# A vision tower with routed experts: order of the first loads, weight splitting, spreads of the values and the experts' first weights

**Profiler page.** The page is one execution under the profiler, slowest core; times in us unless marked ns, Lnnn a source line. Parts: engine busy times, 40 slices in busy tenths (PEclk is TensorE's granted clock), DMA queues, the critical chain, the costliest instruction groups (busy, mean ns, idle before and its releaser), DMA issues.

```text
span 911.0 us, 20636 instructions
## 1 busy us (share of the span) xinstructions
PE 830.6 (91%) x6131; PEld 753.8 (83%) x6132; DVE 523.2 (57%) x1435; ACT 349.9 (38%) x942; POOL 533.5 (59%) x510
## 2 busy tenths in 40 slices
PE   5779999999999999999763599999999999999986
PEld 4668998999989999998653499999999999999952
DVE  1456667777677776775654554545545554545527
ACT  1434565656656566654444211111121111112115
POOL 2354565666665766655565698644647377784151
PEclk8889999999999999999895699999999999999998
DMA  6111222222222222212253634314140134443137
GB/s 206 44 46 52 57 76 66 67 66 78 66 72 65 67 78 61 76 51 84 71 175 103 200 145 156 145 39 150 35 153 26 35 126 156 138 152 93 58 92 248
DMA packets 61654, 88.23 MB, mean 97 GB/s; under 512 B 19477, under 2 KB 49482, under 8 KB 60852
## 3 DMA queue, kind: packets, MB, share of 16 engines
q1 hardware_dynamic: 47904, 41.26, 16.1%
q0 software_dynamic: 11216, 45.02, 14.6%
q10 hardware_dynamic: 2500, 1.52, 0.6%
HBM read 51.27 MB, written 22.80 MB: 81 GB/s over the span
## 4 chain that ended last, share of the span: by engine, by line
PE 79%; SPq 5%; issue 5%; DMA 4%; DVE 3%; POOL 3%; ACT 1%; ACTq 0%; POOLq 0%; DVEq 0%
PE L L788 7%; PE X L1294 5%; PE Y L813 4%; PE X L1295 4%; PE X L1296 4%; SPq L300 4%; PE L L1296 4%; PE L L1295 4%; PE L L1294 4%; PE X L813 4%; PE L L1318 4%; PE L L765 4%; PE Y L1295 3%; PE Y L1294 3%; PE Y L1296 3%
## 5 line engine op out<-in xcount | busy, mean ns | idle before, releaser
L1224 DVE CAST act_high<-L 128x512 fp32r<-128x512 f32 x86 | 53.7, 624 | 167.0 <-PE L L1318 167.0
L1069 POOL TENSOR_TENSOR w_high<-raw,nil 128x5376 fp32r<-128x5376 f32 x7 | 64.0, 9148 | 76.3 <-PE L L1296 76.3
L363 POOL TENSOR_TENSOR ot_low<-work,ot_high 128x216 fp32r<-128x216 f32 x44 | 24.9, 566 | 126.5 <-ACT ot_high L493 126.5
L1294 PE MATMUL L<-w_high,act_high 128*128 x301 | 92.0, 306 | 0.0
L352 POOL TENSOR_TENSOR work<-work 108x768 f32<-108x768 f32 x44 | 69.2, 1574 | 37.5 <-DMA work<-work 36.3
L1296 PE MATMUL L<-w_high,act_low 128*128 x301 | 85.4, 284 | 0.0
L788 PE MATMUL L<-work 128*128 128x108 f32 x616 | 81.1, 285 | 4.4 <-ACT xt_high L463 3.0
L1295 PE MATMUL L<-w_low,act_high 128*128 x301 | 85.0, 283 | 0.0
L1071 POOL TENSOR_TENSOR w_low<-raw,w_high 128x5376 fp32r<-128x5376 f32 x7 | 82.8, 11824 | 0.5
L788 PEld LDWEIGHTS L<-work 128*128 128x128 f32 x616 | 75.5, 199 | 8.6 <-ACT xt_high L463 6.2
L1145 ACT ACTIVATE sg<-Y 128x384 f32<-128x384 f32 x43 | 21.1, 491 | 148.4 <-PE Y L1296 148.4
(11 more groups left out here) (229 smaller groups left out, 2396.4 us busy)
## 6 DMA issues: line engine op xcount, KB each, us to landing
raw<-in_expert_w POOLq DMA_DIRECT2D x6, 2688.0 KB, 9.1
work<-work SPq DMA_DIRECT2D x396, 36.0 KB
work<-in_patches SPq DMA_DIRECT2D x22, 324.0 KB, 3.1
xa<-expert_rows_in SPq DMA_DIRECT2D x43, 128.0 KB, 2.1
raw<-in_expert_w POOLq DMA_DIRECT2D x8, 672.0 KB, 5.9
yt<-expert_rows_out POOLq DMA_DIRECT2D x42, 128.0 KB, 2.4
raw<-token_rows_out POOLq DMA_DIRECT2D x18, 256.0 KB, 4.6
expert_rows_out<-rr SPq DMA_DIRECT2D x22, 128.0 KB, 1.7
```

The lines of the kernel that those rows point to most:

```text
L1069: P.tensor_tensor(h, raw[e % RAW][:], nil[:].to_broadcast([128, EXPERT_COLS]), ALU.add).then_inc(high_part, 1)
L1224: V.tensor_copy(high, src).then_inc(high_done, 1)
L1294: T.matmul(ps, x[0], w_high, start=start, stop=False)
```

**Timings so far.**

| what | value |
|---|---|
| median of three runs | 912.65 us |
| the profiled execution's own time | 912.74 us |
| its span in the profile | 911.0 us |
| PE busy, whole span | 830.6 us (91%) |
| PE busy in 0 to 12, 12 to 24, 24 to 36 us | 5.08, 8.93, 7.68 us |
| PE busy in 36 to 60, 60 to 100 us | 18.89, 36.94 us |
| PE busy in 100 to 380 us (loop) | 274.40 us |
| PE busy in 400 to 430, 430 to 460 us | 27.35, 22.27 us |

**Task.**

```python
x = patches(images) @ W.T + b + pos_embd        # 64 images, 36 tokens each, 256 channels
x = layernorm(x + attention_a(x))               # 16 heads, a window of 64, exp taken twice
y = x + causal_attention_b(rmsnorm(x, ln1_w))   # rope, 16 query heads, 8 key heads
n = rmsnorm(y, ln2_w)
p, i = top_k(softmax(n @ router_w), 2)          # 8 experts, 2 of them for each token
moe = sum(p / sum(p) * (silu(n @ gate[i]) * (n @ up[i])) @ down[i])
out = layernorm(x + y + moe)
```

**Modification.** The first patches, the patch weights and the first constants are issued ahead; SyncE waits for these constants before it issues the second patches and the eight large later weights, and ScalarE issues the fifteen small later constants without such a wait. Two of the five weights (`tokw`, `wv[0]`) are split in step 0. In steps 2, 3, 21, 22 and 23 SyncE issues five of a layer's nine spreads and ScalarE four; the last group (one image) has three spreads in place of nine, two and one. The weights of the first two experts are two transfers of 2.7 MB, which GpSimd issues in step 24 in front of its subtraction.

```diff
 LOOP_END = GROUPS - 2
-PIECES = 4
-PIECE = EXPERT_COLS // PIECES
-WEIGHT_PIECES = {}
-for i, at in enumerate((0, 1, 2, 2, 3, 3, 4, 4)):
-    WEIGHT_PIECES.setdefault(LOOP_END + at, []).append((i // PIECES, i % PIECES))
-assert PIECE * PIECES == EXPERT_COLS
+SHARED_STEPS = (2, 3, GROUPS - 1, GROUPS, GROUPS + 1)
...
                   (eio[:], expert_iota), (base_row[:], base_rows)]
-        late_consts = [(wo[0], a_wo), (win[0:ROWS], window), (wqk[1], b_wqk), (wv[1], b_wv), (ln1c[:], ln1),
-                       (cosT, rope_cos), (sinT, rope_sin), (hm4b, headmask4b), (rotm, rotate), (wo[1], b_wo), (cau[0:ROWS], causal),
-                       (ln2w[0:ROWS], ln2), (routw, router), (rb[:], region_base),
+        late_weights = [(wo[0], a_wo), (wqk[1], b_wqk), (wv[1], b_wv), (cosT, rope_cos), (sinT, rope_sin), (rotm, rotate),
+                        (wo[1], b_wo), (ln2w[0:ROWS], ln2)]
+        late_consts = [(win[0:ROWS], window), (ln1c[:], ln1), (hm4b, headmask4b), (cau[0:ROWS], causal),
+                       (routw, router), (rb[:], region_base),
                        (thr[:], thresholds), (tid[:], tile_ids), (bef[:], before), (cstep[:], col_step),
...
                 if s == 1:
-                    eng.wait_ge(late_loaded, 16 * len(late_consts))
+                    eng.wait_ge(late_loaded, 16 * len(late_weights + late_consts))
                 body(s, s % 2, s)
...
+        def spread_v(eng, l, step, lag, eng_is_sync=True):
+            images = LAST_ROWS // SEQ if step == GROUPS - 1 + lag else IPG
+            places = [(h, b) for h in range(3) for b in range(images)]
+            half = -(-len(places) // 2) if shared(step) else len(places)
+            for h, b in places[:half] if eng_is_sync else places[half:]:
+                eng.dma_start(vrep[l][SEQ * h:SEQ * (h + 1), b], vs[l][SEQ * b:SEQ * (b + 1)]).then_inc(AB[l]["vrep"], 16)
+        def shared(step):
+            return step in SHARED_STEPS
+        def spreads(n):
+            return 144 * n if not isinstance(n, int) or n < GROUPS else 144 * (GROUPS - 1) + 48 * (LAST_ROWS // SEQ)
...
             sp.dma_start(pat[0], patches[:, 0:1].rearrange("p o (t r) -> p (o t) r", r=ROWS)).then_inc(pat_loaded[0], 16)
-            sp.dma_start(tokw, tok_w).then_inc(tokw_loaded, 16)
-            sp.dma_start(pat[1], patches[:, 1:2].rearrange("p o (t r) -> p (o t) r", r=ROWS)).then_inc(pat_loaded[1], 16)
             for dst, src in consts[0::2]:
                 sp.dma_start(dst, src).then_inc(consts_loaded, 16)
-            for dst, src in late_consts[0::2]:
+            sp.wait_ge(consts_loaded, 16 * len(consts))
+            sp.dma_start(pat[1], patches[:, 1:2].rearrange("p o (t r) -> p (o t) r", r=ROWS)).then_inc(pat_loaded[1], 16)
+            for dst, src in late_weights:
                 sp.dma_start(dst, src).then_inc(late_loaded, 16)
-            def spread_v(l):
-                for h in range(3):
-                    for b in range(IPG):
-                        sp.dma_start(vrep[l][SEQ * h:SEQ * (h + 1), b],
-                                     vs[l][SEQ * b:SEQ * (b + 1)]).then_inc(AB[l]["vrep"], 16)
...
                         sp.wait_ge(AB[0]["vx"], s)
-                    spread_v(0)
+                    spread_v(sp, 0, step, 0)
                 if live(step, 2):
...
                         sp.wait_ge(AB[1]["vx"], before_it)
-                    spread_v(1)
+                    spread_v(sp, 1, step, 2)
                 if live(step, 4):
...
-                pool.wait_ge(AB[l]["vrep"], 144 * n)
+                pool.wait_ge(AB[l]["vrep"], spreads(n))
                 if past(n - 1):
...
+            def low_weights(first, end):
+                for i in range(first, end):
+                    w, w_parts = to_split[i]
+                    pool.wait_ge(pat_high, i + 1)
+                    P.tensor_tensor(w_parts[1][:], w, w_parts[0][:], ALU.subtract).then_inc(pat_low, 1)
...
                     expand_v(1, s - 2)
+                if step == GROUPS + 2:
+                    pool.wait_ge(AB[0]["v"], 3)
+                    pool.wait_ge(AB[1]["v"], 1)
+                    pool.wait_ge(AB[0]["y"], 2)
+                    pool.wait_ge(pat_low, len(to_split))
+                    for e in range(RAW):
+                        pool.dma_start(raw[e][:], expert_w[:, e]).then_inc(expert_loaded[e], 16)
                 if live(step, 0):
                     low_x(0, s + 1)
+                if step == 0:
+                    pool.wait_ge(tokw_loaded, 16)
+                    low_weights(0, 2)
                 if live(step, 3):
...
                 if step == 1:
-                    pool.wait_ge(tokw_loaded, 16)
-                    for i, (w, w_parts) in enumerate(to_split):
-                        pool.wait_ge(pat_high, i + 1)
-                        P.tensor_tensor(w_parts[1][:], w, w_parts[0][:], ALU.subtract).then_inc(pat_low, 1)
+                    low_weights(2, len(to_split))
                 if step is None or EMBED_FIRST <= step + 2 < GROUPS:
...
                                     ALU.subtract).then_inc(pat_low, 1)
-                if step == LOOP_END:
-                    pool.wait_ge(AB[0]["v"], 3)
-                    pool.wait_ge(AB[1]["v"], 1)
-                    pool.wait_ge(AB[0]["y"], 2)
-                    pool.wait_ge(pat_low, len(to_split))
-                for e, piece in WEIGHT_PIECES.get(step, ()):
-                    col = slice(piece * PIECE, (piece + 1) * PIECE)
-                    pool.dma_start(raw[e][:, col], expert_w[:, e, col]).then_inc(expert_loaded[e], 16)
                 if step is not None and step >= LOOP_END:
...
         def attention_act(act):
+            act.dma_start(tokw, tok_w).then_inc(tokw_loaded, 16)
             for dst, src in consts[1::2]:
                 act.dma_start(dst, src).then_inc(consts_loaded, 16)
-            for dst, src in late_consts[1::2]:
+            for dst, src in late_consts:
                 act.dma_start(dst, src).then_inc(late_loaded, 16)
...
                     A.activation(vs[0][0:ROWS], Lb[0][0:ROWS, 0:DIM], ACT.Copy).then_inc(AB[0]["vs"], 1)
+                    if shared(step):
+                        act.wait_ge(AB[0]["vs"], s + 1)
+                        if past(s):
+                            act.wait_ge(AB[0]["vx"], s)
+                        spread_v(act, 0, step, 0, False)
                 if live(step, 4):
...
                     A.activation(vs[1][0:ROWS], Lb[2][0:ROWS, 0:DIM], ACT.Copy).then_inc(AB[1]["vs"], 1)
+                    if shared(step):
+                        act.wait_ge(AB[1]["vs"], s - 1)
+                        if past(s - 2):
+                            act.wait_ge(AB[1]["vx"], s - 2)
+                        spread_v(act, 1, step, 2, False)
                 if live(step, 4):
...
                     copy_ot(0, Lb[0], s)
+                if step == 0:
+                    act.wait_ge(tokw_loaded, 16)
                 if step == 1:
                     act.wait_ge(ln_folded, 2 * KT)
-                    for w, w_parts in to_split:
-                        A.activation(w_parts[0][:], w, ACT.Copy).then_inc(pat_high, 1)
+                for w, w_parts in {0: to_split[:2], 1: to_split[2:]}.get(step, ()):
+                    A.activation(w_parts[0][:], w, ACT.Copy).then_inc(pat_high, 1)
                 if step is None or EMBED_FIRST <= step + 2 < GROUPS:
...
                     h, l = (x[:, e % RING * EXPERT_COLS:(e % RING + 1) * EXPERT_COLS] for x in (high, low_))
-                    pool.wait_ge(expert_loaded[e % RAW], 16 * (e // RAW + PIECES))
+                    pool.wait_ge(expert_loaded[e % RAW], 16 * (e // RAW + 1))
                     if e >= RING:
...
                 attention_act(act)
-                act.wait_ge(expert_loaded[0], 16 * PIECES)
+                act.wait_ge(expert_loaded[0], 16)
                 A.activation(high[:, 0:FIRST_COLS], raw[0][:, 0:FIRST_COLS], ACT.Copy).then_inc(first_high, 1)
...
```

**Predicted.** TensorE is nearly always busy in the loop; the change acts on filling and drain, bound by transfers, their issue, GpSimd and ScalarE. 2 + 3 + 1 + 8 - 2 - 1 - 1 = 10 us gives 902.5 us, from 893 to 911.

**After the run.** Change in run time: +1.4%.

The changed kernel took 925.7 us (median of four runs) beside 910.9 us for the kernel before: a ratio of 1.0145, with a 95% interval of 1.0085 to 1.0205. The forecast was 902.5 us; the change made the kernel slower, as the whole interval lies above 1.

What follows compares the result with a forecast made beforehand.

Steps and rivals of the forecast that it cites:

- Sharing in steps 2 and 3 gains 1 us: Filling: sharing spreads relieves the sync queue but puts up to eight issues of about 0.7 us on ScalarE; counted 1 us.
- Four issues in each of steps 21 and 22 cost 2 us: Drain: four issues on ScalarE in each step, ahead of its copies for TensorE; 2 us of loss let through.
- The first constants give 2 us: Filling: 7.88 us wait for the last first constant; early loading takes 2 us off, limited by ScalarE's added issues.
- Moving two weights into step 0 gives 3 us: Filling, step 1: 4.54 us VectorE operation beside GpSimd's weight splitting; moving the two largest splits to step 0 saves 3 us.
- Fewer and undisturbed spreads give 8 us in the drain: Drain, steps 22 to 24: GpSimd's waits of 3.63, 0.80 and 3.75 us for spreads go, 8.2 us, counted as 8.
- Two weight issues in front of GpSimd's subtraction in step 24 cost 1 us: Drain, step 24: issuing both experts' weights ahead of GpSimd's subtraction was counted as a 1 us loss.
- The scatter behind both weights, at worst 4 us, counted as 1 us: Drain: row scatter queued behind 18 us of weights releases a VectorE write some 15 us later; 4 us at worst, counted 1.
- the strongest way to the other side: Drain: scatters of steps 24 and 25 land after both weights, first expert late, ScalarE's issues fully on path (9 us): 916 us.
- The three gains of the filling: Filling: first constants 2 us, weight splitting moved into step 0 3 us, shared spreads in steps 2 and 3 1 us.

**Why the forecast was wrong.**

The forecast was 902.5 us, and the kernel took 925.7 us, 1.45% more than before. The main cause is the sharing of the spreads with ScalarE: without it the rest of the change ran in 897.5 us, 1.6% faster than before, and the sharing alone (with the three spreads in place of nine for the last group), put into the kernel before, gave 927.98 against 912.03 us. The sharing costs 28.2 us of the changed kernel (925.7 less 897.5). In the kernel before it costs 16 us. The difference is what the rest of the change gains: 14.5 us without the sharing, and only some 2 us beside it (927.98 to 925.7).

What it does. An issue takes 0.74 us of ScalarE's queue, and the copies that TensorE waits for stand behind it in the same program order. Four issues in a row keep ScalarE from its next copy for 3.1 us. In step 3 TensorE waited 1.89 and 3.55 us, where it waits 0 and 0.33 us without the sharing; in step 22 it waited 3.66 instead of 0.44 us. Then its clock fell: the mean granted clock of that step is 0.87 instead of 1.00, which mixes the two levels (2.4 and 1.2 GHz). It stood at 1.00 until the second wait and at 0.50 right behind it, and there the same twelve products took 3.09 instead of 1.68 us. Over step 3 and the two drain steps with four issues, waiting made up 11.7 us and slower products 12.4 us of 24.1 us. So half of the loss there is no wait at all. That it is in the main ScalarE's time and not the transfers is shown by a kernel in which ScalarE made unused copies for as long as the issues had held it, and issued none of the spreads: 924.15 us.

The lengths of steps below are taken from one mark of VectorE to the next: the sum of embedding and position in steps 0 to 4, the second residual sum in steps 21 to 25.

Step by step:

- *Sharing in steps 2 and 3 gains 1 us.* This step failed. The stretch up to step 4 ended at 92.2 us with the sharing and at 80.6 us without it: 11.5 us lost, 3.3 us in step 2 and 8.1 us in step 3. The forecast had seen "up to eight issues of about 0.7 us on ScalarE", but set them against the relief of the sync queue, and asked neither which of ScalarE's copies stood behind them nor what TensorE's clock would do. That queue was on the chain of waits before, yet without the sharing step 3 took 18.8 us, of which TensorE was busy for 17.6 us: there was next to nothing to relieve.
- *Four issues in each of steps 21 and 22 cost 2 us.* This term was mis-sized most: these two steps took 26.9 and 25.8 us with the sharing and 19.2 and 17.6 us without, 16 us. The clock was left out of the sum.
- *The first constants give 2 us.* Right in place, and mostly given back. The mark of step 0 came 2.0 us earlier (13.8 to 11.8), that of step 1 only 0.8 us: GpSimd now split the two weights from 20.0 to 24.8 us, just as VectorE scaled other weights, and two of these operations took 1.32 and 1.35 us instead of 0.41 and 0.35 us.
- *Moving two weights into step 0 gives 3 us.* The mechanism was right, and the size too small: the VectorE operation (on two numbers a partition, not five as the forecast had it) went from 4.52 to 1.58 us, and step 2, where it lies, went from 23.1 to 17.0 us in the kernel without the sharing. Of these 6.1 us TensorE had been idle for 2.6 us and busy for 3.5 us longer, at a granted clock of 0.85 instead of 1.00: here too the forecast priced the wait and left out the clock. In the changed kernel the sharing took 3.3 us back. The Trainium skill ("Trainium Architecture — The Big Picture", What this means for kernel authors) states that VectorE and GpSimd contend for a shared port pair under an exclusive lock. The trace agrees for this operation, though VectorE's small operations just ahead of it ran undelayed beside the same row: it ended at 50.83 us with the fourth of four GpSimd operations in a row (50.82 us), and took 1.58 us where the last weight split had ended before it began and two operations of GpSimd ran beside it.
- *Fewer and undisturbed spreads give 8 us in the drain.* The waits named in the forecast did go: all three of GpSimd's expansions start without a wait for a transfer. But they were replaced by GpSimd's waits for ScalarE (10.15 and 12.27 us, where 4.43 and 3.82 us stood without the sharing). The size was about right once SyncE issued all spreads: the four stretches from step 21 to step 25 then took 65.6 us, against 75.2 us before and 80.7 us in the changed kernel, and moving the weights was worth 8.0 us of the whole time (905.5 to 897.5). So the sharing, which the forecast counted among the causes of this gain, was what hid it.
- *Two weight issues in front of GpSimd's subtraction in step 24 cost 1 us.* They took 1.15 us of GpSimd, and no loss shows: the stretches on both sides of them were 13.6 and 14.4 us long, against 15.4 us each before.
- *The scatter behind both weights, at worst 4 us, counted as 1 us.* The size was right: the scatter landed 14.89 us after its issue and held VectorE for 1.70 us (not at all in the kernel without the sharing). As the strongest way to the other side the forecast had named this together with ScalarE's issues, at 916 us. Only the second half was the cause, since with the weights back in pieces the changed kernel still took 924.06 us; and it priced ScalarE's issues at 9 us at worst, where the sharing cost 28.2 us.

The three gains of the filling were forecast as 6 us in all, and without the sharing the mark of step 4 did come 6.1 us earlier than before (80.6 against 86.7 us). That agreement is luck: almost all of it came in step 2, the loads left only some 0.4 us by then, and step 3 gained nothing.

The Trainium skill ("DMA: Bandwidth & Descriptors", Issuing engines are not separate DMA queues) states that transfers of all issuing engines share the same DMA engines, and that issuing from several saves only the sequencer's time, which is "usually small relative to the DMA itself". The first half no run here tests; the measurement decides against the second. One issue took 0.74 us of ScalarE, more than a third of the 2.02 us in which a spread landed after its issue, and four took 3.03 us.

What was not separated: how the 28.2 us divide among the single shared steps. The division above is read from the two traces. The clock was not varied by itself either; its share rests on the busy time of equal numbers of products. A few microseconds of the 28.2 may still belong to the transfers on the second queue: the run with equal stops has an interval of about 3 us to either side. The order of the loads and the splitting were not run apart from each other, so that step 2 owes its 6.1 us to the splitting is read from the trace.

**What to carry to other kernels.**

Before an engine is given transfers to issue, look at what stands behind the issue in its program, and who waits for that: an engine that is busy 38% of the time can still be the one whose next operation is due at once. Price an idle gap of TensorE twice, once for the wait and once for the products after it at the lower clock. And where a change has several parts, test them apart: here one part hid a gain of 1.6% by the others.

**What the hardware showed that I had not expected.**

- The cost of a stop of ScalarE is not proportional to its length. Stops about half a microsecond shorter than four issues gave 916.4 us, equal ones 924.15 us, none 897.5 us. In step 3 the granted clock was 0.93, 0.82 and 1.00 in these three kernels, and TensorE's busy time for the same work 19.2, 22.4 and 17.6 us. Its idle time there was nearly the same with both lengths, 5.2 and 5.5 us: behind a wait of 3.09 us twelve products took 1.68 us, behind one of 2.87 us the same twelve took 3.05 us. In step 2 it was the other way round (granted clock 0.91 with the shorter stops, 1.00 with the longer), so the length of a stop alone does not tell when the clock falls.
- Issuing a 36 KB transfer took about the same from ScalarE as from SyncE, 0.74 and 0.71 us, and more than ScalarE's copy of the 108 x 256 values that it moves a part of (0.37 us).
- A VectorE operation on 108 x 2 numbers lasted 4.52 us while GpSimd ran one operation after another, 1.58 us with a shorter row of them, and 0.23 us in the next step of the kernel without the sharing, when GpSimd stood idle. The like operations just ahead of the first, beside the same row, took 0.15 to 0.17 us each.
